# TensorE's small job of a step moves in front of the turning of probabilities, in all steps but step 4

**Profiler page.** The page is one execution under the profiler, slowest core; times in us unless marked ns, Lnnn a source line. Parts: engine busy times, 40 slices in busy tenths (PEclk is TensorE's granted clock), DMA queues, the critical chain, the costliest instruction groups (busy, mean ns, idle before and its releaser), DMA issues. The chain is left out here.

```text
span 699.2 us, 17826 instructions
## 1 busy us (share of the span) xinstructions
PE 591.9 (85%) x4964; PEld 440.4 (63%) x4964; DVE 567.5 (81%) x1974; ACT 574.5 (82%) x1712; POOL 480.2 (69%) x585
## 2 busy tenths in 40 slices
PE   5578888998889889889888988978889899999940
PEld 4445555666656656566566665645568899999840
DVE  6698888988989989998998998998488666666627
ACT  4167799998988989889898898989677798989824
POOL 2771765956779788797887978866456777656545
PEclk9677999999999999999999999999899999999975
DMA  5999788887888889879788887885667999989128
GB/s 145 304 222 297 224 271 265 236 271 229 257 266 239 263 236 281 253 233 278 232 270 262 240 265 234 275 257 171 221 218 223 297 378 284 286 268 283 58 91 271
DMA packets 183286, 172.25 MB, mean 246 GB/s; under 512 B 18115, under 2 KB 167396, under 8 KB 183190
## 3 DMA queue, kind: packets, MB, share of 16 engines
q1 hardware_dynamic: 177926, 162.54, 76.5%
q0 software_dynamic: 4832, 8.44, 3.6%
q10 hardware_dynamic: 432, 0.14, 0.1%
HBM read 97.94 MB, written 74.63 MB: 247 GB/s over the span
## 5 line engine op out<-in xcount | busy, mean ns | idle before, releaser
L750 ACT ACTIVATE P<-NS,nmax 128x256 f32<-128x256 f32 x512 | 254.3, 505 | 42.4 <-DVE nmax L1393 39.1
L1393 DVE CUSTOM_DVE_ANT_0 NS<-psS,bias 128x256 f32<-128x256 f32 x512 | 185.0, 416 | 1.6 <-PE psS L1015 1.3
L1348 DVE COPY stage<-psDist 128x768 f32<-128x768 f32 x125 | 118.1, 945 | 44.1 <-PE psDist L974 13.5
L1033 PE MATMUL psT<-ident,P 128*128 128x128 f32 x1024 | 139.9, 280 | 15.4 <-ACT PT L761 15.3
L1033 PEld LDWEIGHTS psT<-ident,P 128*128 128x128 f32 x1024 | 117.1, 144 | 41.0 <-ACT P L750 24.1
L761 ACT ACTIVATE PT<-psT 128x512 f32<-128x512 f32 x256 | 136.5, 587 | 0.0
L652 POOL DMA_INDIRECT results_d<-y,row_u x87 | 89.1, 1024 | 41.4 <-issue 22.5
L750 ACT ACTIVATION_READ_ACCUMULATOR P<-NS,nmax 128x1 f32 x512 | 100.8, 197 | 0.0
L1015 PE MATMUL psS<-Kst,Qst 32*128 32x256 f32 x512 | 65.6, 334 | 32.9 <-DVE nmax L1393 28.2
L1537 DVE TENSOR_TENSOR FL<-F,FH 128x384 fp32r<-128x384 f32 x116 | 61.6, 555 | 33.6 <-ACT FH L828 33.6
L820 ACT ACTIVATE F<-psS,b1T 128x384 f32<-128x384 f32 x116 | 65.9, 583 | 23.1 <-PE psS L1132 23.0
(11 more groups left out here) (268 smaller groups left out, 1283.8 us busy)
## 6 DMA issues: line engine op xcount, KB each, us to landing
dist_d<-stage SPq DMA_DIRECT2D x128, 384.0 KB, 3.4
bias<-dist_d SPq DMA_DIRECT2D x256, 192.0 KB, 3.5
wUp<-pairs_d SPq DMA_DIRECT2D x29, 512.0 KB, 5.0
wDown<-pairs_d SPq DMA_DIRECT2D x29, 512.0 KB, 4.9
pairs_d<-pair SPq DMA_DIRECT2D x16, 512.0 KB, 4.3
x<-slots_d SPq DMA_DIRECT2D x29, 193.5 KB, 4.2
raw<-in_L_ffn_w_dram SPq DMA_DIRECT2D x16, 256.0 KB, 4.5
y<-results_d SPq DMA_DIRECT2D x16, 256.0 KB, 5.0
```

Of the source, the lines that this page charges most:

```text
L750: act.activation(P[:, p % 2, h, q, :], NS[:, p % 2, h, q, :], ACT.Exp, scale=-1.0, bias=nmax[:, p % 2, k:k + 1], accum_out=lsum[:, b % 2, ...
L1033: mm = pe.transpose(psT[:, h, S * k + 128 * q:S * k + 128 * q + 128], P[:, p % 2, h, q, 128 * k:128 * k + 128], ident[:])
L1348: dve.tensor_copy(stage[:, p % STAGES, :, :, :], bank[:, :, 0:2 * RW].rearrange("p h (q c) -> p h q c", q=2)).then_inc(dist_out, 1)
L1393: dve.tensor_tensor_reduce(NS[:, p % 2, h, q, :], psS[:, h, S * q:S * q + S], bias[:, p, h, q, :], 1.0, 3e38, ALU.add, ALU.min, nmax[:, p ...
```

**Timings so far.**

| what | before |
|---|---|
| median of 3 runs | 702.04 us (700.87 to 702.79) |
| the profiled execution | 700.95 us, span 699.2 us |
| TensorE matmuls busy | 591.9 us (85%) |
| VectorE busy | 567.5 us (81%) |
| ScalarE busy | 574.5 us (82%) |
| GpSimd busy | 480.2 us (69%) |
| mean granted TensorE clock | 0.953 of full speed |

**Computes.**

```python
h = _layernorm(x) * (1 + ca) + sa
Q, K, V = (h @ W + b, split into 16 heads, for each of the three)
scores = einsum('bhid,bhjd->bhij', Q, K) / sqrt(8)
scores = scores + einsum('bhid,ijd->bhij', Q, rel_table[clip(j - i + 64, 0, 128)])
attn = softmax(scores, axis=-1)
x = x + ga * (einsum('bhij,bhjd->bhid', attn, V).reshape(b, s, e) @ Wo + bo)

h = _layernorm(x) * (1 + cb) + sb
logits = silu(h @ rw1 + rb1) @ rw2 + rb2
k_logits, k_index = top_k(logits, 2)
x = x + gb * sum over the two experts e of
        softmax(k_logits) * (silu(h @ w1[e] + b1[e]) @ w2[e] + b2[e])
```

**Modification.** In every step but step 4 the small job is issued ahead of `turn(*before(b, p))`, with its three waits. In step 4 the order stays as it was. No instruction is added or taken away.

```diff
+X_LATE = (4,)
...
             def step(b, p):
+                def extras():
+                    for name, of in X_OF.get((b, p), ()):
+                        past(pe, dist_out, min(PAIRS * b + p + AHEAD, STEPS))
+                        spare_taken(b, p)
+                        extra(name, of, spare)
+
+                if p not in X_LATE:
+                    extras()
                 if (b, p) > (0, 0):
                     turn(*before(b, p))
+                if p in X_LATE:
+                    extras()
                 later, after = shifted(b, p, AHEAD), shifted(b, p, 1)
-                for name, of in X_OF.get((b, p), ()):
-                    past(pe, dist_out, min(PAIRS * b + p + AHEAD, STEPS))
-                    spare_taken(b, p)
-                    extra(name, of, spare)
                 if after[0] < B:
                     scores(*after, later if later[0] < B else None, (b, p))
```

**Estimate beforehand.** TensorE and VectorE in turn were taken to bound the kernel at step 6. Rounds without choice (5.6 us) and with choice (1.4 us) summed to 7.0 us on 702.04 us: 709.0 us, range 704.5 to 711.5 us.

**Outcome.** The kernel now needs 0.78% more time.

The changed kernel takes 708.3 us (median of 12 runs, 704.54 to 710.74) against 702.42 us for the kernel before (12 runs, 699.11 to 705.3). The ratio is 1.0078, with a 95% interval of 1.0054 to 1.0101: slower by about 5.5 to 5.9 us. The profiled execution took 709.56 us, with a span of 707.8 us.

The account below looks back on a forecast made before the run.

Parts of the forecast that it names:

- The bound: Whole kernel: TensorE and VectorE in turn bound it at step 6, and what VectorE loses there stays lost.
- The steps 1, 2 and 5: TensorE reaches the turning late, straight from its larger job; scores follow both jobs in either order, so nothing changes.
- The wait in step 6: t waits for ScalarE to take "back" behind its psT copies; VectorE gets its copy of the distances 0.8 us later.
- The sum: Both kinds of rounds together: 7.0 us added to 702.04 us, giving 709.0 us.
- Seven rounds without choice: Rounds where VectorE chooses no experts: its wait behind t in step 6 grows seven times, 5.6 us together.
- The rounds with choice: Rounds where VectorE chooses experts: the copy of the distances starts 0.2 us later, 1.4 us in seven rounds.
- The other side: "back" already out, t fills idle 0.49 us, scores 0.32 us earlier: about 699.5 us; chance 0.04 for over 0.3% faster.

**Why the prediction was right.**

**In short.** The kernel became slower by 5.9 us (702.42 to 708.3 us, ratio 1.0078) because TensorE's small job t of step 6, the turning of yT, now waits ahead of the turning of probabilities for ScalarE to free the spare columns, and the turning and the scores wait behind it. ("back" is the small job of step 5, whose result lies in those columns until ScalarE takes it out behind its copies of the turned probabilities, psT.) With that one step put back and the others left in front, twelve rounds (of one batch and eight steps each) took 345.33 us, against 345.35 us in the kernel before and 351.78 us in the changed one. With that step alone in front they took 351.65 us. The times of the whole kernels were 703.32 us with the step put back and 707.62 us with the step alone.

**The bound.** I said that TensorE and VectorE in turn set the end, and that what VectorE loses in step 6 stays lost. It did: step 6 of a round in which VectorE does not choose experts is 0.82 us longer (4.70 instead of 3.88 us from one of VectorE's copies of the distances to the next), and so is the whole round (29.74 instead of 28.92 us). Where VectorE has more of its own work the loss did not stay whole: of 0.88 us in step 6 of round 4, 0.42 us stayed.

**The steps 1, 2 and 5.** I expected nothing of them, because TensorE arrives late there and does both jobs back to back. With these three in front and step 6 as before, the twelve rounds changed by -0.02 us in the traced execution. In round 15 of it the small jobs of steps 1 and 2 do wait for VectorE's copy, 0.58 and 0.76 us, but step 1 takes no more time for it (3.13 us from copy to copy, 3.14 us before). By its times alone that kernel could still be up to 0.7% slower than the old one.

**The wait in step 6.** The forecast was that t must wait until ScalarE, behind its copies of psT, has taken "back". All 14 rounds that have both jobs show the wait, 1.35 us on average (18.9 us together). From the end of "back" to VectorE's copy I had 0.17 + 0.32 + 0.95 + 0.63 = 2.07 us; the trace has 324.99 to 327.10, which is 2.11 us. The hand-over to TensorE took 0.26 us instead of 0.17, and t only 0.24 us instead of 0.32. That these two errors nearly cancel is luck. The loss per round was put at 0.8 us, and 0.82 us came.

This is the pattern that the Trainium skill describes in "Perfetto Trace Analysis", section "Optimization Strategy": gaps that repeat on the engine that should be busy can mean that a buffer for the next tile is not free. The trace agrees: a gap of 1.35 us on average comes once in each of 14 rounds, and what is not free are 256 spare columns of psDist.

**The sum.** Seven rounds without choice were to cost 5.6 us and cost 5.65 us. The rounds with choice were to cost 7 x 0.2 = 1.4 us and cost 0.89 us in six: 0.42 us in round 4, and about 0.1 us in each of the others. That term was mis-sized, in the count (six such rounds, not seven) and in the amount. In rounds 6, 8, 10 and 12 step 5 grew by 0.12 us and step 6 by 0.08 us, together the 0.2 us of the forecast, but 0.10 us came back in step 1. All of it hangs on step 6: with that step alone in front steps 5 and 6 grew by the same 0.20 us together, and with it put back neither grew. Round 4 was counted among the cheap ones, but its step 6 grew by 0.88 us, as in a round without choice, and 0.33 us came back in step 7 and 0.13 us in step 1. The total over rounds 2 to 14 is 6.5 us, against the forecast of 7.0 us and the measured 5.9 us between the medians, whose interval is 3.8 to 7.1 us.

**The other side.** The way to a faster kernel was that "back" is already out when TensorE arrives, so that t fills idle time. It never was: 14 waits in 14 rounds. With ScalarE taking "back" ahead of its copies and t in front the kernel took 705.08 us. In a round without choice TensorE's wait fell to 0.39 us, and the round took 28.98 us. That is 0.06 us more than before the change, so even then t in front gained nothing on the old kernel: the turning starts 0.73 us behind the start of the copies (318.17 and 318.90), as in the old one (317.20 and 317.93), and "back" now pushes the copies back. With "back" first and t behind the turning the round took 29.16 us and the kernel 706.85 us.

**What to carry to other kernels.**

Before a job is moved into the idle time ahead of another, list what each of the two waits for, and which of these waits ends last. The move pays only if the moved job's own wait ends before the idle time is over. Here that wait stood behind the very copies that the turning waited for, so filling a hole of 0.49 us made one of 1.35 us. A job placed in an in-order queue hands its waits to everything behind it; and an engine that takes two results in a fixed order, as ScalarE does with psT and "back", ties their buffers together, so its order and that of the engine which fills them have to be chosen together.

The waits that guard the spare columns cannot simply be left out. Without the wait for "back", t would write over it. As for the wait for VectorE's copy of the distances beside them, the Trainium skill ("PSUM — Partial Sum Buffer", section "PSUM bank collisions raise a hardware error") says that two engines must not touch one bank in the same partitions at once, even at different columns. No run here shows such a collision.

**What the runs showed that I had not expected.**

**The start takes one of two lengths.** The copy of the distances in step 0 of round 1 comes at 68.1 us in the profiled execution before, and at 67.9 and 67.4 us with only step 6 in front and in the changed kernel with "back" taken first. It comes at 71.1 us after the change, at 71.2 us with step 6 put back and at 71.1 us in the kernel before with "back" taken first. Round 0 has no small job at all, and both lengths occur with either order, so these 3 us of the profiled execution are not the change's. Some 2 us of it is ten small operations of VectorE, which take 2.50 us in the kernel before (from 41.77 us) and 4.52 us in the kernel after (from 43.29 us). From the timelines of the kernel before and of the kernel after, one of the ten with the work of GpSimd (POOL) beside it:

```profile
43.43 0.20 POOL L606 TENSOR_TENSOR rstd<-rstd,tmp 128x8 f32<-128x8 f32 x1
...
43.44 0.22 DVE L1367 SCALAR_TENSOR_TENSOR modT<-modT,gabo 128x16 f32<-128x16 f32 x1
```

```profile
45.48 1.04 POOL L554 TENSOR_TENSOR part<-xqk,lowK 128x512 fp32r<-128x512 f32 x1
...
45.59 0.96 DVE L1374 SCALAR_TENSOR_TENSOR modT<-modT,gabo 128x16 f32<-128x16 f32 x1
...
46.59 1.31 DVE L1377 TENSOR_SCALAR gabo<-modT,bo 128x16 f32<-128x16 f32 x1
46.60 1.26 POOL L556 TENSOR_TENSOR Kst<-xqk,part 128x512 fp32r<-128x512 f32 x1
```

The long ones end 0.03 to 0.04 us behind an operation of GpSimd that runs beside them (46.55 behind 46.52, 47.90 behind 47.86), and the same operation takes 0.22 us beside a short one. So they seem to wait for GpSimd, and how long depends on which of its operations they meet; no run takes that work away. In the three long starts VectorE also waits 0.86 to 1.20 us for TensorE's distances ahead of these ten, in the short ones not at all, and where that wait comes from stays open. The start is why the spans of the two profiled executions, 699.2 and 707.8 us, overstate the change.

**The clock fell for one step.** In round 15 of the kernel after, TensorE's eight turnings took 1.95 us instead of 1.04 us. From the stretches of the kernel after (length, TensorE busy, granted clock, DMA share, GB/s), and the turning in its timeline:

```profile
479.00:482.00 3.00, 1.95 (x24) 1.00 0.91 270
482.00:483.00 1.00, 0.70 (x5) 0.88 0.80 267
483.00:484.60 1.60, 1.60 (x8) 0.50 0.89 249
484.60:486.50 1.90, 1.78 (x17) 0.59 0.66 209
486.50:489.00 2.50, 2.10 (x22) 1.00 0.60 163
```

```profile
482.78 1.95 PE L1034 MATMUL psT<-ident,P 128*128 128x128 f32 x8
```

A granted clock of 0.50 is the lower of the two levels, 1.2 GHz. The step from copy to copy took 4.30 us instead of 3.14 us. Before it fell, TensorE had been busy 1.95 of 3.00 us and had stood idle 0.58 us ahead of the small job of that step. In the run with step 6 put back the same wait of 0.58 us stands in the same place, and the clock stayed at 1.00, so the wait alone does not bring it; what does is open.
